# The tail of a fused Mamba-2 and FFN layer on eight cores: waits of the half output products moved to their first matmul, the last gate in two parts, the second half in another PSUM bank

## The chip, the cores and the metric

The kernel runs on the 8 cores of one Trainium2 chip, as one program on every core with its own piece of the tokens. The cores don't exchange anything. The time is that of the slowest core, in microseconds of the device. The kernel before was timed in three runs: 313.57, 313.92 and 313.99 us, median 313.92.

## The reference

`hidden_states` is (4, 256, 512), 4 sequences of 256 tokens. The layer is a Mamba-2 mixer (128 heads of 64 channels, 8 groups, state size 128) whose output is multiplied with a gate made by a ternary FFN:

```
xn = layernorm(x)
gate, xBC, dt = split(xn @ in_proj_w.T)
xBC = silu(causal depthwise conv of 4 taps(xBC) + conv_b);  x', B, C = split(xBC)
dt = softplus(dt + dt_bias);  decay = exp(-exp(A_log) * cumulated dt)
y = (C . B^T * decay) @ (x' * dt)  + D * x'         # per head, causal
y = y * silu(gate)
y = y * rsqrt(mean over the group of y*y + eps) * norm_w
s = y @ out_proj_w.T                                 # 8192 channels -> 512
g = silu((silu(xn @ gate_w.T) * (xn @ up_w.T)) @ down_w.T)
out = x + s * g
```

## The kernel before

Each core has 128 tokens of its own and the 128 tokens before them (zeros at the start of a sequence), 256 in all. The 8192 channels go in 16 units of 512 channels (8 heads), two units to each of the 8 groups. `u` is a unit, 0 to 15; in the tail the code calls the last unit `u` (15) and the one before it `v` (14).

For each unit TensorE (PE in the profile) projects the x channels (`project`, two PSUM banks p_x0 and p_x1), projects the gate (`gate`, two weight items of 6 matmuls each), turns x by token (`x_transposes`), forms the contribution of the earlier tokens (`from_prev`) and of the own tokens (`from_own`, 16 heads' halves of 64 columns), turns the gated y back to channels (`y_transposes`) and multiplies with the output projection (`put_out`). Weights and activations are split in a high and a low part of the type fp32r, so each product is three matmuls: high with high, high with low, low with high. VectorE (DVE) does the convolution taps, the scaling, the gating and the splits of y; ScalarE (ACT) the activations and the high parts of the weights (w_hi, a ring of 8); GpSimd (POOL) the low parts (w_lo, a ring of 15); SyncE (SP) issues the loads of the weights and the two stores. The order of the work of each engine is written out by hand: each engine's stream is a list of calls, the end of each being the lines quoted in the diff below. The engines run in step by semaphores alone, and a wait stands in the stream of its engine: what is behind it waits too.

An instruction that has several semaphores to wait for is built as several instructions: the last wait is its own and each other one is an instruction ahead of it.

The tail is the work on units 14 and 15 after the last projection of x. In it the output product of each of these two units is made in two halves of 256 output columns (`put_half`), so that the result of the first half can be stored while the second is made. A half is 12 matmuls: for `m` 0 to 2 (high y with high weight, high y with low weight, low y with high weight), four tiles `t` of 128 channels. Both units add into the same half bank, `last_out[half]`: p_x0 for half 0 and, in this kernel, p_bc for half 1. In every one of the 48 matmuls `item(...)` is called, which waits for the high and the low part of the weight item (`wait_hi`, `wait_lo`), and for unit 15 a wait for the high or the low part of tile t of the last y stands ahead as well. p_bc is the bank of the FFN: the second half therefore waits for `f_scaled`, the last reading of that bank. p_x0 is also the bank into which the gate of unit 15 goes (`gate_bank`), and p_x1 the one in which the y of unit 15 is formed (`y_bank`).

The last y is turned one tile into each of four banks (`last_y_turned`: p_t, p_t_prev, p_g, p_y), then ScalarE writes its high part (`last_y_high`, hidden_hi in the profile), VectorE its low part (`last_y_low`, hidden_lo). Beside that ScalarE has the silu of the FFN result (`ffn_gate`) and the sum of squares of the last y (`squares`); VectorE the variance (`y_variance`), then the residual (`residual`, two operations on 512 columns) and for each half the last two operations (`total`: L897 and L900), each followed by its store.

Of the kernel before, what the change touches and what calls it, by code (L numbers as in the profile page):

```python
# [147 lines left out]
def build(nc, x_in, w_items, dt_w, param_cols, d_in,  # L148
          gate_t, up_t, down_t, gate_s, down_s, out):
    with ExitStack() as keep:  # L150
# [167 lines left out]

        last_y_turned = (pt, pv, pg, py)
        last_out = (px[0][:, 0:HID // 2], pbc[:, 0:HID // 2])  # L320

# [33 lines left out]
        with nc.Block() as block:  # L355
# [169 lines left out]
            def _(act):  # L525
# [33 lines left out]
                def last_y_high():  # L559

                    act.wait_ge(f_mm, FFN_ITEMS)
                    for t in range(UT):
                        at = (UNITS - 1) * UT + t
                        act.wait_ge(yt_mm, UNITS + t)
                        act.activation(hh[:, t, :], last_y_turned[t][:, 0:P], ACT.Copy,
                                       scale=nw[:, at:at + 1]).then_inc(last_yh_done, 1)
# [47 lines left out]
                def ffn_gate():  # L614
                    act.wait_ge(f_scaled, 1)
                    act.activation(yf[:, :], yf[:, :], ACT.Silu).then_inc(f_done, 1)
# [138 lines left out]
                gate(u)  # L755
                squares(v)
                ffn_gate()
                squares(u)
                last_y_high()

            @block.vector
            def _(dve):
# [102 lines left out]
                def last_y_low():  # L865
                    for t in range(UT):
                        at = (UNITS - 1) * UT + t
                        dve.wait_ge(last_yh_done, t + 1)
                        dve.scalar_tensor_tensor(hl[:, t, :], last_y_turned[t][:, 0:P], nw[:, at:at + 1],
                                                 hh[:, t, :].bitcast(F32), ALU.mult, ALU.subtract).then_inc(last_yl_done, 1)  # L870
# [222 lines left out]
                ffn_scaled()  # L1093
                add_group(w // 2)
                y_variance(u // 2)
                last_y_low()
                residual()
# [3 lines left out]
            def _(pe):  # L1101
# [49 lines left out]

                def gate(u):

# [5 lines left out]
                    else:  # L1159
                        pe.wait_ge(gate_silu, u)  # L1160
                    for p in range(2):
                        hi, lo = item("g", u, p)
# [23 lines left out]
                def put_half(u, half):  # L1186

                    yhi, ylo = (hh, hl) if u == UNITS - 1 else (yh, yl)
                    if u == UNITS - 2 and half == 0:
                        pe.wait_ge(yl_done, UNITS - 1)  # L1190
                        pe.wait_ge(gate_silu, UNITS)
                    elif u == UNITS - 2:
                        pe.wait_ge(f_scaled, 1)
                    for m in range(3):
                        for t in range(UT):
                            if u == UNITS - 1 and m != 1:
                                pe.wait_ge(last_yl_done if m else last_yh_done, t + 1)
                            hi, lo = item("o", u, t // 2)
                            ws = slice(t % 2 * HID + half * HID // 2, t % 2 * HID + (half + 1) * HID // 2)
# [28 lines left out]
                def last_y_transposes():  # L1228
                    pe.wait_ge(y_done, UNITS)
                    pe.wait_ge(dx_done, UNITS)  # L1230
                    for t in range(UT):
                        pe.transpose(last_y_turned[t][:, 0:P], y[(UNITS - 1) % 2][:, t * P:(t + 1) * P],
                                     ident[:, :]).then_inc(yt_mm, 1)
# [163 lines left out]
                ffn(UNITS - FFN_FROM)  # L1397
                gate(u)
                from_own(v)
                from_prev(u)  # L1400
                y_transposes(v)
                ffn(UNITS + 1 - FFN_FROM)
# [79 lines left out]
```

## Time and profile before

| | |
|---|---|
| median of three runs | 313.92 us (313.57 to 313.99) |
| the profiled execution | 315.61 us |
| its span, slowest core (6) | 314.1 us |
| spans of the other cores | 311.2 to 312.4 us |
| PE busy | 301.9 us (96%) |
| PE weight loads busy | 266.6 us (85%) |
| DVE, ACT, POOL busy | 244.2, 248.1, 248.6 us (78 to 79%) |
| DMA | 75.98 MB, mean 242 GB/s |

The span runs from the first to the last instruction of the slowest core; the profiled execution's own time has 1.5 us around it. Busy time is an average over the whole kernel. The tail that is changed is the last 27 us or so of it, in which no weights are loaded any more. There, the order of time on each engine and the chain that ended last say more than the shares. All times below are of core 6, counted from the start of its span.

### The profile page before, as it was taken

What the parts mean: (1) busy time and instruction counts of PE and PEld (TensorE: products, weight loads), DVE (VectorE), ACT (ScalarE), POOL (GpSimd) and SP (SyncE); (2) the same over time, 40 slices, a digit from 0 to 9 for tenths busy, and PEclk for the clock granted to TensorE, in tenths of its full rate; (3) what the DMA queues carried; (4) which work ended last, traced back from release to release, by engine and by line L of the source; (5) the groups of instructions that cost most, each with busy time, mean ns of one, the idle gap of its engine ahead of it and who ended that gap; (6) DMA issues with size and microseconds to landing.
All of it is one profiled execution on the core that took longest, in us unless ns stands there. A gap on an engine that the chain in (4) does not pass through costs nothing.

```text
span 314.1 us, 7806 instructions; the slowest of 8 cores (311.2 to 314.1 us)
## 1 busy us (share of the span) xinstructions
PE 301.9 (96%) x2292; PEld 266.6 (85%) x2292; DVE 244.2 (78%) x545; ACT 248.1 (79%) x432; POOL 248.6 (79%) x138
## 2 busy tenths in 40 slices
PE   5899899999999999999999999999999999999895
PEld 5889689888979889898989889898979899887574
DVE  3588697988875889669885888878887989689842
ACT  2357959999899978998799978997799968983130
POOL 3547569696999949994999949996999879995900
PEclk9799999999999999999999999999999999999995
DMA  7999999769993899979993999969992998000000
GB/s 166 318 355 296 314 353 332 254 205 348 288 344 123 277 320 233 335 249 290 326 337 148 279 313 330 347 187 295 326 341 58 330 310 305 7 1 2 3 0 33
DMA packets 19624, 75.98 MB, mean 242 GB/s; under 512 B 2176, under 2 KB 3328, under 8 KB 18304
## 3 DMA queue, kind: packets, MB, share of 16 engines
q1 hardware_dynamic: 17712, 64.41, 63.1%
q0 software_dynamic: 1728, 11.01, 11.6%
q8 instruction: 20, 0.33, 0.4%
q14 instruction: 20, 0.16, 0.2%
q10 hardware_dynamic: 144, 0.07, 0.1%
HBM read 75.15 MB, written 0.33 MB: 240 GB/s over the span
## 4 chain that ended last, share of the span: by engine, by line
PE 73%; DVE 9%; issue 6%; ACT 6%; POOL 3%; DMA 1%; DVEq 0%; ACTq 0%; POOLq 0%
PE p_x L1147 25%; PE p_g L1167 10%; PE p_o L1181 9%; PE p_y L1261 4%; PE p_y L1252 3%; PE p_bc L1279 3%; ACT w_hi L536 3%; PE p_bc L1127 3%; POOL w_lo L423 2%; PE p_x L1201 2%; PE p_bc L1201 2%; PE p_t_prev L1218 2%; PE p_bc L1130 2%; PE p_t L1225 2%; PE p_t L1218 1%
## 5 line engine op out<-in xcount | busy, mean ns | idle before, releaser
L423 POOL TENSOR_TENSOR w_lo<-w_raw,w_hi 128x1024 fp32r<-128x1024 f32 (+1 forms) x95 | 224.0, 2384 | 13.5 <-ACT w_hi L536 6.8
L536 ACT ACTIVATE w_hi<-w_raw 128x1024 fp32r<-128x1024 f32 (+1 forms) x95 | 95.6, 1046 | 4.0 <-DMA w_raw<-in_dt_w 4.0
L780 DVE SCALAR_TENSOR_TENSOR x_conv<-p_x,param_cols,x_conv 128x255 f32<-128x255 f32 (+2 forms) x192 | 77.6, 474 | 1.5 <-ACT x_conv L548 1.0
L1147 PE MATMUL p_x<-xn_hi,w_hi 128*128 128x256 f32 x256 | 75.0, 293 | 1.2 <-DVE w_lo L768 0.7
L1147 PE MATMUL p_x<-xn_hi,w_lo 128*128 128x256 f32 x256 | 72.4, 283 | 0.0
L1147 PE MATMUL p_x<-xn_lo,w_hi 128*128 128x256 f32 x256 | 72.3, 283 | 0.0
L1147 PEld LDWEIGHTS p_x<-xn_hi,w_hi 128*128 128x128 f32 x256 | 48.8, 191 | 2.4 <-issue 1.5
L1147 PEld LDWEIGHTS p_x<-xn_lo,w_hi 128*128 128x128 f32 x256 | 49.0, 192 | 0.1
L1147 PEld LDWEIGHTS p_x<-xn_hi,w_lo 128*128 128x128 f32 x256 | 48.9, 191 | 0.0
L548 ACT ACTIVATE x_conv<-p_x,param_cols 128x256 f32<-128x256 f32 x64 | 32.4, 556 | 6.0 <-PE p_x L1147 5.4
L579 ACT ACTIVATE decay<-decay,dt_by_token 128x128 f32<-128x128 f32 x104 | 31.7, 393 | 0.0
L454 POOL TENSOR_TENSOR y_rstd<-y_var_eps,minus_half 128x1 f32<-128x1 f32 x8 | 4.5, 560 | 27.0 <-DVE decay L795 24.4
L1167 PE MATMUL p_g<-w_hi,xn_hi 128*128 128x512 f32 x60 | 24.7, 412 | 0.0
L1167 PE MATMUL p_g<-w_lo,xn_hi 128*128 128x512 f32 x60 | 23.6, 393 | 0.0
L1167 PE MATMUL p_g<-w_hi,xn_lo 128*128 128x512 f32 x60 | 23.3, 389 | 0.0
L1181 PE MATMUL p_o<-w_hi,y_hi 128*128 128x512 f32 x56 | 22.6, 404 | 0.2 <-POOL w_lo L423 0.2
L1181 PE MATMUL p_o<-w_lo,y_hi 128*128 128x512 f32 x56 | 22.2, 396 | 0.0
L851 DVE TENSOR_TENSOR y<-p_y,y 128x512 f32<-128x512 f32 x15 | 10.4, 691 | 15.1 <-PE p_y L1261 14.8
L1181 PE MATMUL p_o<-w_hi,y_lo 128*128 128x512 f32 x56 | 22.0, 393 | 0.0
L557 ACT ACTIVATE x_conv<-x_conv 128x512 f32<-128x512 f32 x32 | 19.9, 624 | 2.6 <-DVE x_conv L780 2.6
L548 ACT ACTIVATE bc_conv<-p_bc,param_cols 128x256 f32<-128x256 f32 (+1 forms) x16 | 7.3, 508 | 15.0 <-PE p_bc L1130 13.1
L795 DVE TENSOR_TENSOR decay<-decay,gram_own 128x1024 f32<-128x1024 f32 x16 | 18.9, 1218 | 0.0
(209 smaller groups left out, 617.1 us busy)
## 6 DMA issues: line engine op xcount, KB each, us to landing
w_raw<-in_w_items SPq DMA_DIRECT2D x104, 512.0 KB, 11.9
decay<-cum_rows_dram SPq DMA_DIRECT2D x7, 1024.0 KB, 7.0
ffn_w<-in_gate_t POOLq DMA_DIRECT2D x4, 896.0 KB, 11.2
ffn_w<-in_up_t POOLq DMA_DIRECT2D x4, 896.0 KB, 11.3
ffn_w<-in_down_t POOLq DMA_DIRECT2D x3, 1024.0 KB, 11.2
ffn_scale<-in_gate_s SPq DMA_DIRECT2D x4, 224.0 KB, 14.6
x_tok<-in_x SPq DMA_DIRECT2D x2, 256.0 KB, 3.9
ffn_w<-in_down_t POOLq DMA_DIRECT2D x1, 512.0 KB, 9.8
```

Source lines behind the costliest of these rows:

```text
L423: pool.tensor_tensor(lo_ring[n % NRING][:, cs], raw(n)[:, cs], hi_of(n)[:, cs].bitcast(F32), ALU.subtract).then_inc(lo_pool, 1)
L536: act.activation(hi_of(n)[:, cs], raw(n)[:, cs], ACT.Copy).then_inc(hi_act, 1)
L548: act.activation(dst, src, ACT.Identity, scale=cw[:, col, TAPS - 1:TAPS], bias=cb[:, col:col + 1]).then_inc(tap0, 1)
L557: act.activation(dst, dst, ACT.Silu).then_inc(silu, 1)
L579: last = act.activation(lm[g % 2][:, h, :], lm[g % 2][:, h, :], ACT.Relu, bias=cum[:, at:at + 1], scale=-1.0)
L780: dve.scalar_tensor_tensor(dst[:, s:], src[:, 0:n - s], cw[:, col, TAPS - 1 - s:TAPS - s], dst[:, s:], ALU.mult, ALU.add).then_inc(taps, 1)
L795: dve.tensor_tensor(part, part, gm[:, :].unsqueeze(1).broadcast_to([P, HPU, OWN]), ALU.mult).then_inc(m_done, 1)
L1147: last = pe.matmul(bank[:, t * T:(t + 1) * T], w[:, ks], a[:, k, :], start=k == 0 and m == 0, stop=k == KH - 1 and m == 2)
L1167: last = pe.matmul(gate_bank(u)[:, :], a[:, k, own], w[:, ws], start=k == 0 and m == 0, stop=k == KH - 1 and m == 2)
L1181: last = pe.matmul(po[:, :], a[:, t, :], w[:, ws], start=u % 2 == 0 and t == 0 and m == 0, stop=u % 2 == 1 and t == UT - 1 and m == 2)
L1201: last = pe.matmul(last_out[half], a[:, t, :], w[:, ws], start=u == UNITS - 2 and t == 0 and m == 0, stop=u == UNITS - 1 and t == UT - 1 a ...
L1261: last = pe.matmul(y_bank(u)[half, hs], lm[u // 2 % 2][:, u % 2 * HPU + h, half], x_own(u)[:, hs], start=False, stop=True, skip_group_chec ...
```

## The change

Five edits, all in the tail:

- `put_half` asks for its weight items once, at the head of a half, and only for half 0; for half 1 it takes the tiles without a wait. The waits for the last y's high and low tiles stand in half 0 of unit 15 only. The first half of unit 14 waits for the high part of its y at its first matmul and for the low part at its ninth (`m` 2).
- The second half is in p_x1 and not in p_bc, and no longer waits for `f_scaled`.
- The gate of unit 15 is made in two parts of one weight item: the first, then the own product of unit 14 and the product with the previous tokens of unit 15, then the second part.
- On ScalarE `last_y_high` stands ahead of `ffn_gate` and `squares(u)`.
- On VectorE `last_y_low` stands ahead of `y_variance`.

```diff
-        last_y_turned = (pt, pv, pg, py)
-        last_out = (px[0][:, 0:HID // 2], pbc[:, 0:HID // 2])
+        last_y_turned = (pt[:, 0:P], pv[:, 0:P], pg[:, 0:P], py[:, 0:P])
+        last_out = (px[0][:, 0:HID // 2], px[1][:, 0:HID // 2])
...
                 gate(u)
                 squares(v)
+                last_y_high()
                 ffn_gate()
                 squares(u)
-                last_y_high()
...
                 add_group(w // 2)
+                last_y_low()
                 y_variance(u // 2)
-                last_y_low()
                 residual()
                 total()
...
-                def gate(u):
+                def gate(u, parts=(0, 1)):
...
-                    for p in range(2):
+                    for p in parts:
                         hi, lo = item("g", u, p)
...
                     yhi, ylo = (hh, hl) if u == UNITS - 1 else (yh, yl)
+                    if half == 0:
+                        parts = [item("o", u, p) for p in range(2)]
+                    else:
+                        parts = [(whi[PLACE[n] % NSPLIT], lo_ring[n % NRING]) for n in (AT["o", u, 0], AT["o", u, 1])]
                     if u == UNITS - 2 and half == 0:
-                        pe.wait_ge(yl_done, UNITS - 1)
                         pe.wait_ge(gate_silu, UNITS)
-                    elif u == UNITS - 2:
-                        pe.wait_ge(f_scaled, 1)
+                        pe.wait_ge(yh_done, UNITS - 1)
                     for m in range(3):
+                        if u == UNITS - 2 and half == 0 and m == 2:
+                            pe.wait_ge(yl_done, UNITS - 1)
                         for t in range(UT):
-                            if u == UNITS - 1 and m != 1:
+                            if u == UNITS - 1 and half == 0 and m != 1:
                                 pe.wait_ge(last_yl_done if m else last_yh_done, t + 1)
-                            hi, lo = item("o", u, t // 2)
+                            hi, lo = parts[t // 2]
...
-                gate(u)
+                gate(u, (0,))
                 from_own(v)
                 from_prev(u)
+                gate(u, (1,))
                 y_transposes(v)
```

On TensorE, the gate of unit 15 and what follows it. p_x0<-w_hi is the gate, p_y<-x_dt_own the own product of unit 14, p_x1<-x_dt_prev the previous tokens' product of unit 15, p_g<-ident the turning of unit 14's y. Before:

```order
L1167 MATMUL p_x0<-w_lo9,xn_hi 128x512
L1167 MATMUL p_x0<-w_hi4,xn_hi 128x512 [waits w_hi_by_scalar,w_lo_by_gpsimd]
L1167 MATMUL p_x0<-w_hi4,xn_lo 128x512
L1167 MATMUL p_x0<-w_lo10,xn_hi 128x512
L1261 MATMUL p_y<-x_dt_own,decay1 64x64 [waits x_dt_own_done,m_done,y_skip_added]
L1252 MATMUL p_x1<-x_dt_prev,gram_prev 128x512 [waits x_dt_prev_done,gram_done,x_taps]
L1225 MATMUL p_g<-ident,y0 128x128 [waits y_done,d_x_done]
```

Now:

```order
L1167 MATMUL p_x0<-w_lo9,xn_hi 128x512
L1265 MATMUL p_y<-x_dt_own,decay1 64x64 [waits x_dt_own_done,m_done,y_skip_added]
L1256 MATMUL p_x1<-x_dt_prev,gram_prev 128x512 [waits x_dt_prev_done,gram_done,x_taps]
L1167 MATMUL p_x0<-w_hi4,xn_hi 128x512 [waits x_taps,w_hi_by_scalar,w_lo_by_gpsimd]
L1167 MATMUL p_x0<-w_hi4,xn_lo 128x512
L1167 MATMUL p_x0<-w_lo10,xn_hi 128x512
L1229 MATMUL p_g<-ident,y0 128x128 [waits y_done,d_x_done]
```

The two products moved up past the six matmuls of the gate's second item.

On TensorE, the half products of unit 15 (y is hidden_hi and hidden_lo) with what stands in the brackets to be waited for. Before:

```order
L1201 MATMUL p_x0<-w_hi7,hidden_hi 128x256 [waits last_y_hi_done,w_hi_by_scalar,w_lo_by_gpsimd] x2
L1201 MATMUL p_x0<-w_lo13,hidden_hi 128x256 [waits w_hi_by_scalar,w_lo_by_gpsimd] x2
L1201 MATMUL p_x0<-w_hi7,hidden_lo 128x256 [waits last_y_lo_done,w_hi_by_scalar,w_lo_by_gpsimd] x2
L1201 MATMUL p_bc<-w_hi7,hidden_hi 128x256 [waits last_y_hi_done,w_hi_by_scalar,w_lo_by_gpsimd] x2
L1201 MATMUL p_bc<-w_lo13,hidden_hi 128x256 [waits w_hi_by_scalar,w_lo_by_gpsimd] x2
L1201 MATMUL p_bc<-w_hi7,hidden_lo 128x256 [waits last_y_lo_done,w_hi_by_scalar,w_lo_by_gpsimd] x2
```

Now:

```order
L1205 MATMUL p_x0<-w_hi7,hidden_hi 128x256 [waits w_hi_by_scalar,w_lo_by_gpsimd,last_y_hi_done]
L1205 MATMUL p_x0<-w_hi7,hidden_hi 128x256 [waits last_y_hi_done]
L1205 MATMUL p_x0<-w_lo13,hidden_hi 128x256 x2
L1205 MATMUL p_x0<-w_hi7,hidden_lo 128x256 [waits last_y_lo_done] x2
L1205 MATMUL p_x1<-w_hi7,hidden_hi 128x256 x2
L1205 MATMUL p_x1<-w_lo13,hidden_hi 128x256 x2
L1205 MATMUL p_x1<-w_hi7,hidden_lo 128x256 x2
```

The matmuls are the same 12 in each half; the waits are gone from all but the first half's, and there a matmul has one where it had three.

On ScalarE, the end of its stream, as one difference (y is the silu of the last gate, square the sums of squares, hidden_hi the high part of the last y, ffn_y the FFN's silu):

```order
 L572 ACTIVATE y<-p_x 128x512
 L606 ACTIVATE square,sum_squares<-y 128x512
-L616 ACTIVATE ffn_y<-ffn_y 128x512
-L606 ACTIVATE square,sum_squares<-y 128x512
 L565 ACTIVATE hidden_hi<-p_t,param_cols 128x128
 L565 ACTIVATE hidden_hi<-p_t_prev,param_cols 128x128
 L565 ACTIVATE hidden_hi<-p_g,param_cols 128x128
 L565 ACTIVATE hidden_hi<-p_y,param_cols 128x128
+L616 ACTIVATE ffn_y<-ffn_y 128x512
+L606 ACTIVATE square,sum_squares<-y 128x512
```

The two activations on whole tiles now come after the four of the last y.

## Rows read from the trace of the kernel before

**Rows 1.** Chain that ended last, core 6, its end: start us, us, what.

```profile
294.50 0.69 DVE y_hi L856
...
296.06 0.35 DVE y_lo L861
...
296.88 0.35 PE p_x L1201
...
297.26 2.71 PE p_x L1201 x11
...
300.54 2.73 PE p_bc L1201 x12
...
303.97 2.66 PE p_x L1201 x9
...
307.00 3.90 PE p_bc L1201 x12
...
310.99 0.49 DVE square L897
...
311.57 0.42 DVE mixer_out L900
```

**Rows 2.** The same chain in a step far from the tail.

```profile
254.74 2.86 PE p_x L1147 x24
...
262.19 2.75 PE p_g L1167 x12
```

**Rows 3.** Timeline of PE: start us, us, engine line op, idle before.

```profile
290.70 1.15 PE L1261 MATMUL p_y<-x_dt_own,decay 128*64 128x64 f32 x32
...
293.35 0.63 PE L1225 MATMUL p_g<-ident,y 128*128 128x128 f32 x4 [0.44 <-DVE y L851]
...
294.83 1.15 PE L1261 MATMUL p_x<-w_raw,decay 128*64 128x64 f32 x32
...
299.91 0.30 PE L1232 MATMUL p_t<-ident,y 128*128 128x128 f32 x1
```

**Rows 4.** Timeline of DVE.

```profile
288.62 0.70 DVE L846 TENSOR_TENSOR p_y<-p_y,d_x 128x512 f32<-128x512 f32 x1 [0.17 <-DVE p_y L839]
...
292.41 0.69 DVE L851 TENSOR_TENSOR y<-p_y,y 128x512 f32<-128x512 f32 x1 [0.26 <-issue]
...
293.89 0.70 DVE L846 TENSOR_TENSOR p_x<-p_x,d_x 128x512 f32<-128x512 f32 x1 [0.17 <-DVE p_x L839]
...
296.32 0.68 DVE L851 TENSOR_TENSOR y<-p_x,y 128x512 f32<-128x512 f32 x1
...
298.39 0.74 DVE L886 SCALAR_TENSOR_TENSOR mixer_out<-p_o,y_rstd,mixer_out 128x512 f32<-128x512 f32 x1
299.91 0.21 DVE L874 TENSOR_SCALAR y_var<-sum_squares 128x1 f32<-128x1 f32 x1 [0.78 <-ACT square L606]
300.23 0.15 DVE L877 TENSOR_SCALAR y_var_eps<-y_var 128x1 f32<-128x1 f32 x1
...
302.61 0.69 DVE L940 TENSOR_TENSOR mixer_out<-mixer_out,x_tok 128x512 f32<-128x512 f32 x1
307.10 0.48 DVE L897 SCALAR_TENSOR_TENSOR square<-p_x,y_rstd,ffn_y 128x256 f32<-128x256 f32 x1 [3.80 <-PE p_x L1201]
```

**Rows 5.** Timeline of ACT.

```profile
298.56 0.63 ACT L616 ACTIVATE ffn_y<-ffn_y 128x512 f32<-128x512 f32 x1 [4.59 <-DVE ffn_y L932]
...
300.31 0.37 ACT L565 ACTIVATE hidden_hi<-p_t,param_cols 128x128 fp32r<-128x128 f32 x1 [0.50 <-PE p_t L1232]
...
301.07 0.38 ACT L565 ACTIVATE hidden_hi<-p_y,param_cols 128x128 fp32r<-128x128 f32 x1
```

**Rows 6.** Timeline of POOL.

```profile
288.57 9.36 POOL L423 TENSOR_TENSOR w_lo<-w_raw,w_hi 128x1024 fp32r<-128x1024 f32 x4
```

**Rows 7.** Stretches: stretch, us, busy of PE, PEld, DVE, ACT, POOL, granted clock, DMA share, GB/s.

```profile
303.25:306.95 3.70, 3.67 (x13) 2.21 (x13) 0.05 (x1) 0.00 (x0) 0.00 (x0) 1.00 0.00 0
306.98:310.90 3.92, 3.90 (x13) 3.19 (x12) 0.91 (x2) 0.00 (x0) 0.00 (x0) 0.50 0.10 33
```

More of the change, by code:

```diff
@@ L564, in last_y_high @@
                         act.wait_ge(yt_mm, UNITS + t)
-                        act.activation(hh[:, t, :], last_y_turned[t][:, 0:P], ACT.Copy,
+                        act.activation(hh[:, t, :], last_y_turned[t], ACT.Copy,
                                        scale=nw[:, at:at + 1]).then_inc(last_yh_done, 1)
@@ L868, in last_y_low @@
                         dve.wait_ge(last_yh_done, t + 1)
-                        dve.scalar_tensor_tensor(hl[:, t, :], last_y_turned[t][:, 0:P], nw[:, at:at + 1],
+                        dve.scalar_tensor_tensor(hl[:, t, :], last_y_turned[t], nw[:, at:at + 1],
                                                  hh[:, t, :].bitcast(F32), ALU.mult, ALU.subtract).then_inc(last_yl_done, 1)
@@ L1231, in last_y_transposes @@
                     for t in range(UT):
-                        pe.transpose(last_y_turned[t][:, 0:P], y[(UNITS - 1) % 2][:, t * P:(t + 1) * P],
+                        pe.transpose(last_y_turned[t], y[(UNITS - 1) % 2][:, t * P:(t + 1) * P],
                                      ident[:, :]).then_inc(yt_mm, 1)
```

## The prediction

> **What bounds the kernel now.** I read the chain that ended last first, then the timeline of each engine over the same stretch, then the clock. The chain [rows 1] is to show that from 296.88 us the end of the kernel hangs on TensorE alone: four half products of 12 matmuls and four transposes, up to 310.9, then two VectorE operations to 311.99 and 2.1 us of store to the end of the span at 314.1. Its pitches are what matters: 2.71 us for 11 matmuls with two waits each (0.246 each), 2.73 for 12 (0.228), 2.66 for nine of unit 15, where eight of the 12 have three waits (0.30), and 3.90 for the last 12 (0.325). A matmul of the same shape and type, with no wait of its own, stands in the projection: 24 in 2.86 us [rows 2], 0.119 each. All 48 have their operands ready long before, but for the last y's tiles. So I read the other half of the pitch as the time to issue the extra wait instructions: about 0.12 us for one, 0.23 for two.
>
> Ahead of 296.88 the chain is on VectorE [rows 1]: y_hi, then the last of the four y_lo, which ends at 296.41. The first half product starts 0.47 later, though TensorE has only the own product at 294.83 behind it and is idle from about 296. The low part is needed by the last four of the 12 matmuls only.
>
> **The change part by part.**
>
> *The gate in two parts.* A gate is 12 matmuls in 2.75 us [rows 2], a part 1.38. Without the second part the own product of unit 14 could start at 290.70 - 1.38 = 289.32. It needs the skip added on VectorE, which ends at 288.62 + 0.70 = 289.32 [rows 4]; from such an end to the own product it took 0.24 (294.59 to 294.83, [rows 3, 4]). So it starts at 289.56, 1.14 earlier. Own and previous product took from 290.70 to 292.91, the start of the 0.44 idle ahead of the transposes at 293.35 [rows 3]: 2.21. They end at 291.77, the gate's second part at 293.15. What waits for the own product is the gating on VectorE at 292.41, with 0.26 idle ahead of it [rows 4]; that is all that can be won there, since VectorE was busy up to 292.15. I take 0.26, the bounds are 0 and 0.34 (the last gating overlaps its predecessor's end by 0.09: 296.32 against 296.41). The gate's silu comes 2.4 us later than before; its reader, the gating of unit 15, is at 296.06, so this is hidden, with over 2 us to spare. The turning of y starts at 293.15, when the part is done. The FFN product and the own product of unit 15 behind it go on VectorE's time: 294.83 - 0.26 = 294.57, end about 295.67.
>
> *The first half of unit 14.* It now waits for y_hi (ends 295.19 - 0.26 = 294.93) and starts at 295.67 behind the own product, not at 296.88. With 0.1 for the waits at its head, eight matmuls at 0.12 end at 296.73; y_lo is done at 296.15; four more end at 297.2.
>
> *The last y.* It is gated at 296.32 - 0.26 = 296.06, done at 296.74 [rows 4], and with 0.25 to reach TensorE it is ready at 296.99, so TensorE is again the later one: the four transposes start at 297.25, against 299.91 [rows 3], and end at 297.7. ScalarE's four high parts began 0.40 behind the first of them, 0.25 apart [rows 5]: 297.65 to 298.79.
>
> *The other bank.* The bank of the FFN is read until f_scaled, on VectorE about 298.2; the second half would have waited till 298.45 for it. It now starts at 297.7: 0.75 us on TensorE. Whether this reaches the end is told below; I put it at nothing.
>
> *The half products.* 12 at 0.12 each: second half of unit 14 to 299.15; first half of unit 15, with 0.1 at its head, to 300.7; second half to 302.15. Its inputs are ready: w_lo of unit 15, the last of four on GpSimd, at 297.93 [rows 6]; the high parts at 298.79; the low parts, behind VectorE's adding of a group (298.39 + 0.74 - 0.26 = 298.87, [rows 4]) and four in about 1.05, at 299.9, wanted from 300.2. TensorE is thus done 8.75 us sooner than 310.9.
>
> *The orders of ScalarE and VectorE.* ffn_gate and the last sum of squares are now behind the high parts. ffn_gate starts at about 298.7, and the sum of squares ends 0.1 later than 299.80 [rows 5]: 299.9. Then by the old distances [rows 4] the variance at 300.0, its second operation at 300.33, the residual's two operations at about 300.5 and 301.3, ending at 301.97 (302.61 + 0.69 = 303.30 before). GpSimd's power lies beside the residual. This is what is late next: the last two operations of each half can't start before 301.97 + 0.17. Half 0: 302.15 to 303.16; half 1 overlaps it by one operation: its second operation 303.74 to 304.16. Half 1's product must be there by about 303.15 and is at 302.3, so TensorE has 0.9 us of slack: this is also why the bank is worth nothing here (with f_scaled waited for, TensorE ends at 302.9).
>
> *Sum.* The last operation ends at 304.16, not 311.99: 7.8 us less. The stores are 1 us apart instead of 4, each of 128 KB; I leave the 2.1 us behind the last operation and keep 0.3 for them in the range. The span goes from 314.1 to 306.3, the profiled execution from 315.61 to 307.8, and since the median of the runs shown, 313.92, is 1.7 below that execution, the median to 306.1. Nothing else of the kernel is touched, and the tail has the same form on every core, so the slowest core stays the slowest.
>
> **Two rules weighed.** The rows give 0.12 without a wait and 0.23 to 0.33 with two or three [rows 1, 2]. The Trainium skill (Advanced Engine Details and Errata, Sequencer Loop and Engine Queue Depths) says that engine instructions are put into a queue, 64 deep on TensorE, and that others can be read and queued meanwhile. By that rule waits that are long met would be taken beforehand and cost nothing; the pitch would be that of the matmuls, which is the rival of the unchanged pitch below.
>
> The granted clock was 1.00, so 2.4 GHz, from 303.25 to 306.95 and 0.50, so 1.2 GHz, over the last half [rows 7], after TensorE had issued a matmul only every 0.23 to 0.35 us since 296.88. The Trainium skill (TensorE: Matmul & The Clock Gate, What's actually happening) says that the throttled clock is the default and activity releases it. By that rule the denser half products would keep the clock up, which lowers the chance of the clock rival.
>
> **The rivals.**
>
> *The slower clock comes all the same.* For it: it did come here, in every way of the same tail; the idle behind 292.91 stays in part. Against it: the same 24 matmuls are now packed at twice the rate, and the tail ends before 306.95. If both half products of unit 15 ran at 1.2 GHz, 24 at 0.24 from 299.15 are done at 304.95, the last two operations of half 1 at 306.05: 5.9 us less, 308.0.
>
> *The pitch stays.* If the 0.246 is of these matmuls (their moving operand is half a row of a wide tile) and not of the waits, only the earlier start and the gaps are won: 295.67 + 2.95 + 0.44 + 2.73 + 2.95 + 2.95 = 307.7, and up to 308.65 with the 3.90 of the last half. With 0.1 and 1.0 behind it the last operation ends at 308.8 to 309.7: 310.7 to 311.6, I take 311.1. Against it: the pitch grows from 0.23 to 0.34 where a third wait is added at the same clock and shape.
>
> *Slower.* ScalarE's high parts now stand in front of ffn_gate and the last sum of squares, and wait for the last transposes; everything up to the stores hangs behind them. From the first of these transposes to the last operation's end it is, by the times above, 304.16 - 297.25 = 6.9 us, and 2.1 to the end. So the kernel gets slower from the point where the transposes start later than 305.1, 5.2 us later than before. Something ahead of them would have to stall by 7.8 us, such as the gate's second part or its silu; with a stall of 8.5 it would be 314.6. For it speaks only that this order had no such dependence before; against it, that w_hi, w_lo and the convolution of the second part are ready at 290.7 already.
>
> *The edits don't do what they say.* The listing above has the waits gone and the two products moved. Excluded.
>
> **How the numbers follow.** Forecast 306.1: 0.68. The clock: 0.17. The pitch stays: 0.09. Slower: 0.02. The rest, 0.04, lies between the first three. Within the forecast the unknowns are 0 to 0.34 for the gate, 0.3 for the stores, 0 to 0.4 at each of the heads of the half products (hidden up to 0.9) and 0.5 for ScalarE's and VectorE's distances in a new order: 305.3 to 307.3. The range takes in the clock: 305.2 to 308.7. A measurement of this kernel can tell 0.2% (0.6 us) from no change; faster by more 0.96, within it 0.02, slower 0.02.
>
> **What would show it.** Right: half products with a pitch of 0.12 in the timeline of PE; the own product of unit 14 at about 289.6 on the slowest core; the last transposes 2.7 us earlier; no idle ahead of the gating; the last chain no longer TensorE but VectorE's residual and ScalarE's sum of squares, TensorE waiting for nobody. Wrong: a pitch over 0.2 at a granted clock of 1.00 (the waits weren't it), a clock of 0.50 from 299 on, VectorE's low parts or w_lo as releasers of half products of unit 15, or a tail ahead of 285 that is longer than before.

## The result and the profile after

The changed kernel takes 306.0 us, median of four runs (305.74 to 306.55), against 313.96 (313.57 to 315.23) for the kernel before: 0.9733 of it, interval 0.9703 to 0.9763, 8.0 us less. In a later session it was 306.54 against 314.32, ratio 0.973 (0.9689 to 0.977). Forecast were 306.1 and a range of 305.2 to 308.7. A ratio with its interval is taken from executions in the chip's faster state alone, so it isn't quite the quotient of the two medians; of the later executions three were in a slower state (342.73 for half_rest, 332.25 and 331.01 for the kernel before).

| | before | after |
|---|---|---|
| median | 313.96 | 306.0 |
| profiled execution | 315.61 | 306.55 |
| span of the slowest core | 314.1 (core 6) | 305.0 (core 5) |
| spans of the other cores | 311.2 to 312.4 | 303.2 to 304.8 |
| mean granted clock by core | 0.983 to 0.991 | 0.996 to 1.000 |
| PE busy | 301.9 | 292.9 |
| DVE busy | 244.2 | 243.9 |

The two spans of the slowest core aren't a fair pair. In the profile of before, core 6 came to the tail 1.8 to 2.8 us later than the others. So a mark is wanted that no edit touches: the start of the last addition of the skip on VectorE (the row at 288.62 in [rows 4], the operation ahead of the own product of unit 14). From it to the end of the last VectorE operation it is 23.34 to 23.43 us before and 15.37 to 15.43 after, on all 8 cores, in each of two profiles of the changed kernel. The mark itself lies anywhere between 285.6 and 287.4 us after the start in the first of them. I call that distance the tail; it tells tenths of a microsecond that the medians of whole runs don't.

The tail is thus 8.0 us shorter. On core 6 of before the mark was at 288.62, on core 5 of after at 287.40, so 1.22 is to be taken from each forecast moment to find it in the rows below.

The chain that ended last, after (start us, us, what):

```profile
288.25 1.15 PE p_y L1265 x32
...
294.47 1.57 PE p_x L1205 x12
296.04 0.11 PE p_t L1236
...
296.53 0.47 ACT hidden_hi L565 x2
...
297.52 1.06 DVE hidden_lo L869 x4
...
298.63 0.22 DVE y_var L874
...
299.12 0.70 DVE mixer_out L938
...
299.92 0.70 DVE mixer_out L940
...
301.78 0.49 DVE square L897
...
302.36 0.42 DVE mixer_out L900
```

In [rows 1] the 14 us before the last two operations lay on TensorE alone. Now the chain leaves TensorE at the transposes of the last y. It goes over ScalarE's high parts, VectorE's low parts, the variance and the residual (L938, L940), then the last operations. The timeline of PE (start us, us, engine line op, idle before):

```profile
288.25 1.15 PE L1265 MATMUL p_y<-x_dt_own,decay 128*64 128x64 f32 x32
...
291.84 0.63 PE L1229 MATMUL p_g<-ident,y 128*128 128x128 f32 x4
...
294.40 0.72 PE L1205 MATMUL p_x<-w_hi,y_hi 128*128 128x256 f32 x4
...
295.88 0.27 PE L1236 MATMUL p_t<-ident,y 128*128 128x128 f32 x1
...
296.23 0.72 PE L1205 MATMUL p_x<-w_hi,y_hi 128*128 128x256 f32 x4
...
297.73 0.63 PE L1205 MATMUL p_x<-w_hi,hidden_hi 128*128 128x256 f32 x4
...
299.15 0.63 PE L1205 MATMUL p_x<-w_hi,hidden_hi 128*128 128x256 f32 x4
...
300.09 0.63 PE L1205 MATMUL p_x<-w_hi,hidden_lo 128*128 128x256 f32 x4
```

Groups of four matmuls of a half product follow each other every 0.46 to 0.57 us, so 0.12 each (0.14 where a new group starts), as in the projection of [rows 2]. The transposes at 293.35 in [rows 3] had 0.44 idle before them; those at 291.84 have none. TensorE's last record ends at 300.72, and VectorE wants that half at 301.78:

```profile
287.40 0.70 DVE L846 TENSOR_TENSOR p_y<-p_y,d_x 128x512 f32<-128x512 f32 x1 [0.17 <-DVE p_y L839]
...
290.90 0.69 DVE L851 TENSOR_TENSOR y<-p_y,y 128x512 f32<-128x512 f32 x1
...
298.63 0.21 DVE L874 TENSOR_SCALAR y_var<-sum_squares 128x1 f32<-128x1 f32 x1
...
300.85 0.48 DVE L897 SCALAR_TENSOR_TENSOR square<-p_x,y_rstd,ffn_y 128x256 f32<-128x256 f32 x1 [0.24 <-PE p_x L1205]
301.44 0.42 DVE L900 TENSOR_TENSOR mixer_out<-mixer_out,square 128x256 f32<-128x256 f32 x1
301.78 0.48 DVE L897 SCALAR_TENSOR_TENSOR square<-p_x,y_rstd,ffn_y 128x256 f32<-128x256 f32 x1
302.36 0.42 DVE L900 TENSOR_TENSOR mixer_out<-mixer_out,square 128x256 f32<-128x256 f32 x1
```

The gating at 290.90 has lost the 0.26 of idle that it had at 292.41 in [rows 4]. The idle of 3.80 in front of L897 at 307.10 has become 0.24. The profile names TensorE as what ended it, but that half had been done since about 299.3; what counts is the residual's last operation, which starts at 299.92 and ends at 300.61.

### The profile page after: what moved, and what is told of

The parts are those of the page before. It is cut to its first block, busy times and chain, and to the rows that moved or that the text cites. A ratio compares the mean times of both kernels' runs of the same rounds, so it can differ in the third digit from the quotient of the medians.

```text
span 305.0 us, 7711 instructions; the slowest of 8 cores (303.2 to 305.0 us)
## 1 busy us (share of the span) xinstructions
PE 292.9 (96%) x2292; PEld 260.7 (85%) x2292; DVE 243.9 (80%) x545; ACT 248.2 (81%) x432; POOL 249.0 (82%) x138
## 4 chain that ended last, share of the span: by engine, by line
PE 77%; ACT 7%; DVE 6%; issue 5%; POOL 3%; DMA 1%; DVEq 0%; ACTq 0%; POOLq 0%
PE p_x L1147 25%; PE p_g L1167 11%; PE p_o L1181 11%; PE p_y L1265 5%; PE p_y L1256 4%; PE p_bc L1283 3%; PE p_bc L1127 3%; POOL w_lo L423 2%; ACT w_hi L536 2%; PE p_bc L1295 2%; PE p_t_prev L1222 2%; PE p_bc L1130 2%; PE p_t L1222 2%; PE p_t L1229 2%; DMA x_tok<-in_x 1%
## 5 line engine op out<-in xcount | busy, mean ns | idle before, releaser
L454 POOL TENSOR_TENSOR y_rstd<-y_var_eps,minus_half 128x1 f32<-128x1 f32 x8 | 4.9, 613 | 26.9 <-DVE decay L795 24.4
L851 DVE TENSOR_TENSOR y<-p_y,y 128x512 f32<-128x512 f32 x15 | 10.4, 691 | 14.8 <-PE p_y L1265 14.8
L1181 PE MATMUL p_o<-w_lo,y_hi 128*128 128x512 f32 x56 | 22.2, 396 | 0.0
L548 ACT ACTIVATE bc_conv<-p_bc,param_cols 128x256 f32<-128x256 f32 (+1 forms) x16 | 7.4, 511 | 14.3 <-PE p_bc L1130 13.2
```

What stands on the lines that cost most here:

```text
L548: act.activation(dst, src, ACT.Identity, scale=cw[:, col, TAPS - 1:TAPS], bias=cb[:, col:col + 1]).then_inc(tap0, 1)
L1181: last = pe.matmul(po[:, :], a[:, t, :], w[:, ws], start=u % 2 == 0 and t == 0 and m == 0, stop=u % 2 == 1 and t == UT - 1 and m == 2)
```

## The experiments

In brief, with the tail from the mark to the last operation's end over the cores, and the end of TensorE's last matmul from the same mark:

| kernel | median us | tail us | TensorE's end |
|---|---|---|---|
| before | 313.96 | 23.34 to 23.43 | 22.2 to 22.3 |
| changed | 306.0, 306.54 | 15.37 to 15.43 | 13.3 to 13.4 |
| waits_back | 312.78 | 21.70 to 21.74 | 20.6 |
| hoist_alone | 307.52 | 16.41 to 16.43 | 15.0 to 15.1 |
| low_first | 308.05 | 15.98 to 16.04 | 13.9 to 14.0 |
| wait_counts | 310.31 (one run) | 18.38 to 18.52 | 17.3 to 17.4 |
| orders_back | 306.62 | 16.10 to 16.12 | 14.7 to 14.8 |
| gate_whole | 306.68 | 15.82 to 15.83 | 13.8 |
| bank_back | 306.53 | 15.37 to 15.44 | 14.0 to 14.2 |
| early_variance | 306.02 | 14.89 to 14.91 | 13.3 to 13.4 |
| half_rest | 305.69 | 14.57 to 14.58 | 13.3 to 13.4 |
| half_rest_bank | 307.64 | 15.52 to 15.67 | 14.4 to 14.6 |

The kernel before, run beside them, was 313.99 in the session of waits_back, orders_back, gate_whole and bank_back, 315.0 in that of hoist_alone, low_first, wait_counts and early_variance, 314.32 in that of half_rest, half_rest_bank and the second timing of the changed kernel. So the medians are compared by their ratios, and differences of half a microsecond by the tails.

### waits_back: only the waits of the half products put back

```diff
-                    if half == 0:
-                        parts = [item("o", u, p) for p in range(2)]
-                    else:
-                        parts = [...]
...
-                            if u == UNITS - 1 and half == 0 and m != 1:
+                            if u == UNITS - 1 and m != 1:
...
-                            hi, lo = parts[t // 2]
+                            hi, lo = item("o", u, t // 2)
```

> The changed kernel with only the waits of the half output products put back as they were (two or three at each of the 48 matmuls); the bank, the gate in two parts and the new orders stay. Theory (an issue cost of about 0.12 us for each wait beyond an instruction's own): pitches of 0.23 to 0.25 us with two waits and 0.30 to 0.34 with three at a granted clock of 1.00, TensorE ends the tail again, and the time is 5.5 to 6.2 us over the changed kernel, 311.5 to 312.2. Rival (the pitch came from waits not yet met, which the other edits meet earlier): pitches stay near 0.12 and the time within 0.6 us of 306.0. On the clock: with the thin pitch it should fall to 0.50 within the half products of unit 15 again; if it stays at 1.00, the thin pitch isn't what makes it fall.

Measured: 312.78 us, ratio to before 0.9969 (0.995 to 0.9987); the tail is 6.3 us longer than the changed kernel's. Its chain, core 4:

```profile
294.22 2.83 PE p_x L1201 x12
...
300.47 2.66 PE p_x L1201 x9
...
304.52 3.22 PE p_x L1201 x10
```

2.83 for 12 is 0.236, with two waits each; 2.66 for nine is the 0.30 of [rows 1]. The rival falls: these waits were all met and cost the same. The latest of them, for the last low part of y, was met at 298.92 on this core, over 3 us before the first matmul that asks for it. The stretches of this kernel (columns as in [rows 7]):

```profile
303.00:305.00 2.00, 1.97 (x7) 1.10 (x6) 0.91 (x2) 0.00 (x0) 0.00 (x0) 0.94 0.00 0
305.00:307.00 2.00, 2.00 (x8) 1.85 (x8) 0.00 (x0) 0.00 (x0) 0.00 (x0) 0.50 0.19 66
```

The clock falls to 0.50 again, here at about 304.8, 17.6 behind the mark. The last ten matmuls took 0.32 each, nearly all of them at it. The tail is 0.1 over the upper end of the expectation; the median is 0.6 over it, as it was reckoned from 306.0 and the changed kernel had 306.54 another time. It is the waits, and not their readiness, that cost 6.3 of the 8.0.

### wait_counts: met waits added by number

```diff
+                            if half == 1:
+                                done = ((z_done, 1), (dt_done, 1), (rows_done, 1), (gram_done, 1), (esuf_done, 1))
+                                for s, value in done[0:m + (1 if u == UNITS - 2 else 2)]:
+                                    pe.wait_ge(s, value)
                             hi, lo = parts[t // 2]
```

> The changed kernel with waits on semaphores that were met long ago (steps of the dt part and the first group) added to the matmuls of the second halves: in unit 14 one at each of the first four matmuls, two at each of the next four, three at the last four; in unit 15 two, three and four. Theory (an instruction carries one wait at no cost, each further one costs about 0.11 us): pitches 0.12, 0.23, 0.34 in unit 14 and 0.23, 0.34, 0.45 in unit 15. Rival (each wait costs the same, the first too): 0.17 with one. Rival (only the weight items' semaphores cost, as GpSimd or ScalarE still add to them): 0.12 throughout.

Measured, in one profile (core 6). First the four matmuls with one wait, then the four with two, then four of unit 15's first half with none (p_x<-w_lo,hidden_hi):

```profile
296.98 0.72 PE L1209 MATMUL p_x<-w_hi,y_hi 128*128 128x256 f32 x4
297.53 0.78 PE L1209 MATMUL p_x<-w_lo,y_hi 128*128 128x256 f32 x4
...
300.56 0.64 PE L1209 MATMUL p_x<-w_lo,hidden_hi 128*128 128x256 f32 x4
```

Four with one wait begin at 296.98 and the next group at 297.53: 0.14 each, with the start of a new group in it; the changed kernel has 0.56 for the same four without a wait. So the first wait is free. The loads of weights, one for each matmul, show the rest at single instructions: three waits in the first four lines, four in the last two.

```profile
298.69 0.19 PEld L1209 LDWEIGHTS p_x<-w_hi,y_lo 128*128 128x128 f32 x1 [0.15 <-issue]
299.03 0.19 PEld L1209 LDWEIGHTS p_x<-w_hi,y_lo 128*128 128x128 f32 x1 [0.15 <-issue]
...
302.51 0.19 PEld L1209 LDWEIGHTS p_x<-w_lo,hidden_hi 128*128 128x128 f32 x1 [0.15 <-issue]
302.85 0.19 PEld L1209 LDWEIGHTS p_x<-w_lo,hidden_hi 128*128 128x128 f32 x1 [0.15 <-issue]
...
304.10 0.19 PEld L1209 LDWEIGHTS p_x<-w_hi,hidden_lo 128*128 128x128 f32 x1 [0.26 <-issue]
304.55 0.19 PEld L1209 LDWEIGHTS p_x<-w_hi,hidden_lo 128*128 128x128 f32 x1 [0.26 <-issue]
```

0.34 with three, 0.45 with four, and with two the 0.23 of [rows 1]: 0.11 for each wait beyond the first. The rivals (0.17 with one; 0.12 throughout) fall. These semaphores are none of the weight items', so it is the number of waits that counts and not what they wait for. One thing I hadn't expected is that two waits cost less where they stand behind matmuls with at most one. The four in unit 14 took 0.22 each (the next group starts at 298.39), and the first four of unit 15's second half took 0.69 in all, 0.17 each, and not 0.9:

```profile
301.51 0.69 PE L1209 MATMUL p_x<-w_hi,hidden_hi 128*128 128x256 f32 x4
302.20 1.37 PE L1209 MATMUL p_x<-w_lo,hidden_hi 128*128 128x256 f32 x4
303.69 1.85 PE L1209 MATMUL p_x<-w_hi,hidden_lo 128*128 128x256 f32 x4
```

The latter stand behind a first half in which no matmul but the first has more than one wait. I read this so: part of their issue is done while those before them run, as long as something is queued; in a long row of matmuls that each have two or more waits nothing is queued any more, and the issue sets the pitch. The pitches fit this, but no run here shows the queue itself.

### hoist_alone: the waits' part of the change without the others

```diff
+                    if half == 0:
+                        parts = [item("o", u, p) for p in range(2)]
+                    else:
+                        parts = [...]
                     if u == UNITS - 2 and half == 0:
                         pe.wait_ge(yl_done, UNITS - 1)
...
-                            if u == UNITS - 1 and m != 1:
+                            if u == UNITS - 1 and half == 0 and m != 1:
...
-                            hi, lo = item("o", u, t // 2)
+                            hi, lo = parts[t // 2]
```

> The kernel before with the hoisting of the waits alone (weight items once per unit at the head of half 0, the last y's tiles in half 0 only); the wait for the low part of unit 14's y stays at the front, the second half stays in the FFN's bank behind f_scaled, the gate is whole, the orders are old. By the same working as in the prediction, from the rows of the kernel before: half products at 0.12 us, high parts of the last y behind ffn_gate and the sum of squares, residual ending about 302.7, last operation about 304.9 on the scale where it was 311.99, so 7.1 us less than before: 306.8 to 307.2. If the parts simply added up, the runs so far (6.8 for the waits, 0 to 0.5 for each other part) would leave 6.8 or less: 307.2 or more.

Measured: 307.52, ratio 0.9773 (0.9739 to 0.9807), the tail 7.0 us shorter than before (7.1 expected). The median is 0.3 over the expectation, in a session in which the kernel before was 1 us over its old median. Put in first, the hoisting is worth 7.0; taken out last, 6.3. The rest of the change, the four other edits and the later wait for the low part of unit 14's y, adds 1.0 together. Taken out one at a time, as in the next four experiments, these parts are worth 0.6 (the later wait), 0.7 (the orders), 0.4 (the gate) and 0.0 (the bank), more than they add together, so they can't simply be summed.

### low_first: the wait for the low part of unit 14's y at the first matmul

```diff
-                        pe.wait_ge(yh_done, UNITS - 1)
+                        pe.wait_ge(yl_done, UNITS - 1)
...
-                        if u == UNITS - 2 and half == 0 and m == 2:
-                            pe.wait_ge(yl_done, UNITS - 1)
```

> The changed kernel with the wait for the low part of unit 14's y at the first of the half products again instead of at the ninth. The low part ends 0.5 us behind the own product of unit 15. Theory: the first half product starts 0.7 to 0.9 us later (0.5 and the four waits at its head, now not hidden), the transposes of the last y too, ScalarE's chain and the end with them: 0.6 to 0.9 us longer. Rival (VectorE is the bound and has work, so it hides): within 0.2.

Measured: tail 0.6 to 0.65 longer; 308.05 us, ratio 0.9785 (0.9747 to 0.9823). The end of its chain, core 0:

```profile
295.30 1.14 DVE y_lo L861 x4
296.43 0.14 issue
296.57 1.66 PE p_x L1203 x12
```

The half product starts 0.14 behind the low parts and 0.63 later than in the changed kernel, where 0.7 to 0.9 were expected; the tail is within the expectation, at its lower end. VectorE doesn't hide it: the transposes, ScalarE's high parts and with them VectorE's low parts come later. The median is further off, 1.5 to 2.1 us above the changed kernel's, in executions from 306.81 to 309.48; in the profiled one the mark of core 0 is at 288.94 and those of the others at 286.88 or before, so there the rest comes from ahead of the tail.

### orders_back: ScalarE's and VectorE's old orders

```diff
-                last_y_high()
                 ffn_gate()
                 squares(u)
+                last_y_high()
...
-                last_y_low()
                 y_variance(u // 2)
+                last_y_low()
```

> The changed kernel with ScalarE's and VectorE's old orders at the end (FFN silu and last sum of squares ahead of the high parts of the last y, variance ahead of its low parts). Theory: ScalarE's high parts start 1.9 us later, the low parts end 1.4 later, the residual starts 0.9 later and the time is 0.7 to 1.1 us longer. Rival (the order makes no difference since both do the same work): within 0.2.

Measured: 306.62, ratio 0.9782 (0.9757 to 0.9807), tail 0.7 longer. ScalarE's high parts start 1.9 later behind the mark, as expected, and the residual 0.7 later, where 0.9 was expected. The timeline of VectorE, core 0:

```profile
296.13 0.74 DVE L886 SCALAR_TENSOR_TENSOR mixer_out<-p_o,y_rstd,mixer_out 128x512 f32<-128x512 f32 x1
297.65 0.21 DVE L874 TENSOR_SCALAR y_var<-sum_squares 128x1 f32<-128x1 f32 x1 [0.78 <-ACT square L606]
...
299.12 0.68 DVE L938 TENSOR_TENSOR mixer_out<-mixer_out,ffn_y 128x512 f32<-128x512 f32 x1
```

VectorE is idle for 0.78, as in the row at 299.91 of [rows 4], while it waits for the sum of squares. The order doesn't change the work; it fills this gap with the low parts. The two engines' orders were put back together, so what each is worth isn't shown. VectorE's alone isn't what matters: early_variance, below, has the variance ahead of the low parts as here, but the sum of squares early, and is faster still.

### gate_whole: the last gate in one piece

```diff
-                gate(u, (0,))
+                gate(u)
                 from_own(v)
                 from_prev(u)
-                gate(u, (1,))
```

> The changed kernel with the last gate in one piece ahead of the own product of unit 14. Theory (only the gap ahead of VectorE's gating is won by the split): own product 1.1 to 1.2 us later, 0.26 us of idle ahead of the gating again, every later step 0.3 later, time 0.2 to 0.4 us longer. Rival (the 1.1 us of the own product counts in full): 1.1 us longer. Rival (no effect, hidden): within 0.1.

Measured: 306.68, ratio 0.9772 (0.9759 to 0.9785), tail 0.44 longer, a little over the 0.2 to 0.4 expected. The own product of unit 14 is 1.24 later behind the mark, so the rival, that this counts in full, falls. Core 6, VectorE at the gating:

```profile
290.76 0.69 DVE L851 TENSOR_TENSOR y<-p_y,y 128x512 f32<-128x512 f32 x1 [0.27 <-issue]
```

TensorE's weight loads of unit 15's own product and of the first half product, same core:

```profile
293.19 1.01 PEld L1265 LDWEIGHTS p_x<-w_raw,decay 128*64 128x64 f32 x32 [0.36 <-issue]
294.37 0.53 PEld L1205 LDWEIGHTS p_x<-w_hi,y_hi 128*128 128x128 f32 x4 [0.17 <-issue]
```

The idle is back (0.27) and the gating is 0.30 later after the mark (3.79 against 3.49). The remaining 0.13 is the gap of 0.17 between the own product of unit 15 and the half product behind it. In the changed kernel (core 5, the same two) there is none:

```profile
293.32 1.01 PEld L1265 LDWEIGHTS p_x<-w_raw,decay 128*64 128x64 f32 x32 [0.36 <-issue]
294.40 0.53 PEld L1205 LDWEIGHTS p_x<-w_hi,y_hi 128*128 128x128 f32 x4
```

Both have the same waits at the head, and the high part of y is done 0.8 us before the own product's end in both. Why the head's waits are hidden in the one and not in the other, no run here shows.

### bank_back: the second half in the FFN's bank

```diff
-        last_out = (px[0][:, 0:HID // 2], px[1][:, 0:HID // 2])
+        last_out = (px[0][:, 0:HID // 2], pbc[:, 0:HID // 2])
...
                         pe.wait_ge(yh_done, UNITS - 1)
+                    elif u == UNITS - 2:
+                        pe.wait_ge(f_scaled, 1)
```

> The changed kernel with the second half in the FFN's bank again and the wait for f_scaled at its head. Theory (VectorE ends the tail and TensorE has 0.9 us of slack): the second half of unit 14 starts about 1.0 us later (behind VectorE's scaling of the FFN), TensorE's last matmul about 1 us later, and the time is 0 to 0.2 us longer. Rival (TensorE's end counts): 0.8 to 1.0 us longer.

Measured: TensorE's end is 0.7 to 0.9 later, and the tail is the same to 0.01 us (15.37 to 15.44). The second half of unit 14 now waits for VectorE's scaling (core 1):

```profile
297.89 0.71 PE L1207 MATMUL p_bc<-w_hi,y_hi 128*128 128x256 f32 x4 [0.56 <-DVE ffn_y L932]
```

The median of 306.53 (ratio 0.9766, 0.9753 to 0.978) says nothing against it: the changed kernel itself had 306.0 and 306.54. This edit alone is worth nothing in this kernel.

### early_variance and half_rest: a shorter path on VectorE

```diff
+                squares(u)
                 last_y_high()
                 ffn_gate()
-                squares(u)
...
-                ffn_scaled()
                 add_group(w // 2)
-                last_y_low()
+                ffn_scaled()
                 y_variance(u // 2)
+                last_y_low()
```

> A version meant to be faster than the changed kernel. ScalarE takes the last sum of squares ahead of the high parts of the last y, where it is idle; VectorE adds the group between the two FFN operations, whose dependence leaves a gap of 0.17 us, and takes the variance ahead of the low parts; two waits that others imply are dropped at the last operations. Theory (VectorE is busy without a break from the gating on, so only gaps and the wait for the sum count): high parts 0.1 later, end 0.3 to 0.6 us earlier. Rival (ScalarE's high parts bound the chain): 0 to 0.1 later.

(At the last operations the wait for the sum of squares, which the wait for GpSimd's power implies, is dropped as well; the expectation's second dropped wait stayed.) Measured: tail 14.9, 0.5 shorter than the changed kernel's; 306.02, ratio 0.9726 (0.9697 to 0.9754). Then, on top of it, the residual by halves; each of the last two operations' halves waits for its own half of the residual only:

```diff
-                    dve.tensor_tensor(oacc[:, :], oacc[:, :], yf[:, :], ALU.mult).then_inc(rest_done, 1)
-                    dve.wait_ge(rest_done, 1)
-                    dve.tensor_tensor(oacc[:, :], oacc[:, :], x[:, 1, :], ALU.add).then_inc(rest_done, 1)
+                    for cs in halves:
+                        dve.tensor_tensor(oacc[:, cs], oacc[:, cs], yf[:, cs], ALU.mult).then_inc(rest_done, 1)
+                    for half, cs in enumerate(halves):
+                        dve.wait_ge(rest_done, 1 + half)
+                        dve.tensor_tensor(oacc[:, cs], oacc[:, cs], x[:, 1, cs], ALU.add).then_inc(rest_done, 1)
...
```

> early_variance with the residual in halves: both halves' multiplication, then both halves' addition of x, so that half 0 can be finished without waiting for the whole. Theory (VectorE's dependence gaps of 0.1 to 0.2 us and the serial residual count): from the skip's adding to the last operation's end 14.5 to 14.7 us (early_variance 14.9, changed kernel 15.4); TensorE's last matmul ends at 13.3, and with two operations behind it 14.5 is the floor. In the time 0.7 to 0.9 us less than the changed kernel. Rival (more and smaller operations cost VectorE as much as the gaps): 14.9 or more.

Measured: tail 14.57, 0.8 shorter than the changed kernel's. In the time 305.69 against 306.54 in the same session, ratios to before 0.9707 (0.9661 to 0.9753) and 0.973; the medians differ as expected, but their intervals overlap, so the gain is shown by the tail and not by the times. The end of its chain, core 0:

```profile
296.01 4.26 PE p_x L1207 x36
...
300.50 0.49 DVE square L896
...
301.09 0.42 DVE mixer_out L899
```

TensorE is the bound again: 36 matmuls in 4.26 us, then the two last operations. With that the bank should count after all. half_rest_bank is half_rest with the edit of bank_back:

> half_rest with the second half in the FFN's bank and behind f_scaled. In the changed kernel this bank cost nothing, as VectorE had more to do behind TensorE. Here f_scaled comes 0.4 us later than there and TensorE is at its floor. Theory: TensorE's last matmul at about 14.5 instead of 13.3, last operation 1.0 to 1.3 us later than in half_rest. Rival (the bank is worth nothing in any order): within 0.2 of half_rest.

Measured: tail 15.52 to 15.67, 0.95 to 1.1 longer, with TensorE's end at 14.4 to 14.6, as expected; 307.64, ratio 0.9756 (0.9708 to 0.9803). The median is 1.95 longer; in the profiled execution the mark of the slowest core is at 289.67 and those of the others at 287.24 or before, so this too is in part from ahead of the tail. The same edit is worth 0.0 us in the changed kernel and 1.0 in this one.

### after_again

> The changed kernel once more, beside the two versions of this call. Expected: 305.7 to 306.6, and from the start of the last skip's adding on VectorE to the last operation's end 15.4 us, as in its first profile.

Measured: 306.54 us, tail 15.37 to 15.43, as in the first profile of this kernel.

## Why the prediction was right, and where it was off

The forecast of the time, 306.1, came closer than the measurement can tell: the same kernel had 306.0 once and 306.54 another time. The fairer comparison is the tail, with 7.8 us less forecast and 8.0 measured.

*The pitch of the half products* was the term on which the sum stood: 0.12 us forecast, 0.12 measured, and wait_counts shows that the waits beyond the first cost 0.11 each. The Trainium skill (Advanced Engine Details and Errata, Sequencer Loop and Engine Queue Depths) has engine instructions pushed into a queue, 64 deep on TensorE. Read as in the prediction, this would have made the waits free. The measurement decides: the four matmuls at 0.17 in wait_counts fit that rule in part, but in a row of 48 with two or three waits each it doesn't hide them (0.23 to 0.33 each).

*The first half and the last y* came at 294.40 and 295.88, forecast (less 1.22) at 294.45 and 296.03; the second halves at 296.23 and 299.15, forecast 296.48 and 299.48; TensorE's end at 300.72 against 300.93. The 0.1 forecast at each head wasn't there.

*VectorE and ScalarE* were what is late next, as forecast: the variance came at 298.63 (forecast 298.8), the last residual operation at 299.92 (300.1), the last operations ended at 302.78 (302.94). The way there was a little different. The forecast hung the variance on ScalarE's sum of squares; the chain names VectorE's low parts, and the sum of squares, done at 298.53, was there 0.1 before the variance. The forecast's 299.80 for the old end of the sum of squares has no row of its own in [rows 5]; it is the end of the accumulator's reading (299.62 and 0.18 long), 0.11 ahead of the variance at 299.91 in [rows 4]. The stores took 2.2 us behind the last operation, with 2.1 assumed.

*The gate in two parts* is the step that was off: 0.26 forecast, with bounds of 0 and 0.34, and 0.44 by the tail of gate_whole. The mechanism was right and its size, 0.30, within the bounds (the gap at the gating, which the profile attributes to no releaser, went as forecast); that the split also takes away 0.13 at the head of the half product wasn't in the sum at all, which had 0.1 for that head either way. So the edit was worth more than forecast, and this is part of why the tail is 0.2 shorter than forecast.

*The bank at nothing*: shown by bank_back; and half_rest_bank shows that this was a statement about 0.9 us of slack, not about the bank.

*The rivals.* The pitch stays: excluded, the pitch halved. Slower by the order on ScalarE: the transposes on which it hangs came 2.8 us earlier after the mark, not 5.2 later. The slower clock: on all 8 cores of both profiles the changed kernel's granted clock was 1.00 from the mark to the end of TensorE's work, 13.3 to 13.4 behind the mark. Whether the denser work kept it there isn't shown. In the kernel before, the clock fell to 0.50 between 18 and 20 us behind the mark on seven cores (18.4 on core 6), in waits_back between 16 and 18.5 on all (17.6 on core 4), later than the changed kernel's matmuls end. But on core 4 of the kernel before it was at 0.50 from 10.9 to 14.3 behind the mark and again from 21.1, so a fall within 13.3 us does occur when the matmuls are thinly packed. Its row (stretch and columns as in [rows 7]; the mark is at 286.42):

```profile
298.00:300.00 2.00, 2.00 (x12) 2.00 (x11) 1.34 (x6) 1.14 (x4) 0.55 (x1) 0.50 0.00 0
```

The Trainium skill (TensorE: Matmul & The Clock Gate, What's actually happening) says that the throttled state is the default and activity releases it. The rows agree, as from the mark on the clock falls only behind thinly packed work or none, but they don't separate the denser packing from the shorter tail.

The clock isn't what made the old tail long. Core 4, with the extra stretch at 0.50, has a tail of 23.41, core 6 (the fall at 18.4) one of 23.37 and core 3 (at 20.0) one of 23.43. From the mark on these three worked for 4.6, 3.9 and 2.3 us at 0.50, and their tails differ by less than 0.1.

## What to carry to other kernels

On TensorE, count the waits per matmul as if they were work (here 0.11 us for each beyond the first): where one instruction after the other waits for two or three semaphores, long met or not, ask once at the head of the group, in the order in which the operands come, and leave each matmul at most one. All this was measured on matmuls with a pitch of 0.12 us; how many waits a longer one hides was not. Before pricing such an edit, work out which engine has the work left afterwards, since from there on nothing more is won; an edit that is worth nothing today (another bank) may be worth a microsecond once that engine's path is shortened. And for effects of some tenths, measure from a mark behind which only the changed part lies, on all cores.

## What was not expected of the hardware

GpSimd's power on one column (L454) took 0.55 us before and 0.97 in the changed kernel, where VectorE's L938, an operation on two tiles of SBUF, runs beside it; in half_rest, beside the low parts, which read one operand from PSUM, it is 0.55 again. The changed kernel's timeline of GpSimd, core 5:

```profile
299.25 0.97 POOL L454 TENSOR_TENSOR y_rstd<-y_var_eps,minus_half 128x1 f32<-128x1 f32 x1 [2.47 <-DVE y_var_eps L877]
```

And half_rest's, core 0:

```profile
297.39 0.55 POOL L454 TENSOR_TENSOR y_rstd<-y_var_eps,minus_half 128x1 f32<-128x1 f32 x1 [1.10 <-DVE y_var_eps L877]
```

It cost nothing here, as the residual ran longer. The pattern holds in all 13 profiles, on all 8 cores of each: 0.97 to 0.98 in the seven in which L938 runs beside it, 0.55 in the six in which the low parts do. That the two operations contend is argued from this; no run changes it alone.

The tail behind the mark is the same to 0.15 us on the eight cores of every profile, while the mark itself moves by 0.6 to 3.9 us between them (285.8 to 289.7 in half_rest_bank). So most of the scatter of this kernel's times comes from before the tail.
